# A first phase with five ring buffers, identity sums ahead of the broadcasts, and modulation rows on two engines

## What was changed

- Ahead of the groups of chunk 0 the list is ordered anew: 4 preps instead of 14 stand there, and the other preps are spread beside the groups; VectorE no longer takes any of them, GpSimd takes all.
- VectorE computes five of the first twelve blocks of the modulation (`vrow`): it accumulates products over the 8 tiles, and TensorE sums over partitions by matmuls with ones in `mod_cols`. The columns of four blocks share a PSUM bank and one copy (`late`).
- All five modulation buffers are loaded at the start, ahead of the constants.
- The ring holds five buffers for chunk 0 (the same memory, cut by 256 tokens) and four afterwards; in group n TensorE issues the identity sum of group n - 3 between the B and the C broadcast, instead of that of n - 2 behind them.
- Sums of the norms are issued in two parts; for the second norm of chunk 0 the first part covers six tiles and does not wait for the last ones. This norm is spread over 7 groups of chunk 1 instead of 11, and the other four groups go to pass 0.

```diff
+BY_VECTOR = [2, 4, 6, 9, 11]
+BY_TENSOR = [b for b in range(MOD_BLOCKS) if b not in BY_VECTOR]
+LATES = [range(MOD_EACH * n, MOD_EACH * (n + 1)) for n in range(3)] + [range(b, b + 1) for b in range(3 * MOD_EACH, MOD_BLOCKS)]
...
-RING, C_SLOTS, C_FIRST = 4, 3, 5
+RING, C_SLOTS = 4, 3
+RING_FIRST, C_FIRST = 5, 5
...
-LEAD = 11
+LEADS = [7] + [11] * (CHUNKS - 1)
...
+TAIL_FIRST = {0: [("sum", 0)], 1: [("sum2", 0)], 2: [("cen", i) for i in range(PAIRS)], 3: [("sq", 0), ("sq2", 0)], 4: [("rstd", 0)],
+              5: [("norm", 0), ("norm", 1), ("aff", 0), ("norm", 2), ("norm", 3), ("aff", 1)], 6: [("aff", 2), ("aff", 3)]}
...
-PREP_BEFORE = 14
-PREP_V = [i for i in range(PREP_BEFORE) if i % 2]
+PREP_BEFORE = 4
...
+    out = [("sum", 0, 0), ("sum2", 0, 0)] + row(0) + [("lprep",)] + cen(0, 0) + [("rowc", 0)] + row(1) + vrow(2) + [("rowc", 1)]
+    out += prep() + [("sq", 0, 0), ("sq2", 0, 0), ("consts",), ("col", 0), ("col", 1), ("col", 2)] + row(3) + vrow(4) + [("rowc", 3)]
+    out += prep() + [("rstd", 0, 0), ("col", 3)] + row(5) + [("rowc", 5)] + vrow(6) + [("late", 0), ("col", 4), ("col", 5)] + prep()
+    out += [("norm", 0, 0, q) for q in range(PAIRS)] + row(7) + [("rowc", 7), ("col", 6), ("col", 7), ("late", 1), ("mod", 0)] + row(8)
+    out += [("aff", 0, 0, q) for q in range(PAIRS)] + [("rowc", 8)] + vrow(9) + prep() + [("col", 8), ("proj", 0), ("col", 9)] + row(10)
+    out += [("xs", 0), ("lx", 1), ("rowc", 10), ("dt", 0, 0), ("dt", 0, 1)] + vrow(11) + [("sp", 0, 0), ("col", 10), ("col", 11), ("late", 2), ("mod", 1)]
+    out += [("ini", 0, 0), ("soft", 0, 0), ("sp", 0, 1), ("keep", 0, 0), ("soft", 0, 1), ("keep", 0, 1), ("first",)]
...
+        if n % NS == 3 and n > NS:
+            out.append(("evac", n // NS - 1))
         out += at.get(n, [])
         out += head(1, n - 3)
-        if n % NS == 2 and n > NS:
-            out.append(("evac", n // NS - 1))
...
-    for n in range(LEAD):
+    for n in range(LEADS[0]):
         out += [("grp", 1, n)]
...
+        def ring_of(c, n):
+            if c == 0:
+                at = n % RING_FIRST * 2 * CH[0]
+                return ring[:, :, :, :].rearrange("p r a t -> p (r a t)")[:, at:at + 2 * CH[0]].rearrange("p (a t) -> p a t", a=2)
+            return ring[:, n % RING, :, 0:CH[c]]
...
         def ring_free(engine, c, n):
-            before = group_id(c, n) - RING
-            if 0 <= before < GROUPS:
-                engine.wait_ge(pe_y, before + 1)
-            elif before >= GROUPS:
-                engine.wait_ge(g_add, before - GROUPS + 1)
+            if c == 0 and n >= RING_FIRST:
+                engine.wait_ge(pe_y, n - RING_FIRST + 1)
+            elif c == 1 and n < RING:
+                engine.wait_ge(pe_y, min(GROUPS, GROUPS - 2 + n))
+            elif c:
+                engine.wait_ge(g_add, group_id(c, n) - RING - GROUPS + 1)
...
+            def sum_split(k, c):
+                return ND - 2 if (k, c) == (1, 0) else ND // 2
...
                         if n + 2 <= GROUPS:
                             b_bcast(n + 2)
+                        if n >= 3:
+                            add_states(n - 3)
                         if n + 3 <= GROUPS:
                             c_bcast(n + 3)
-                        if n >= 2:
+                        if n + 1 == GROUPS:
                             add_states(n - 2)
...
+                elif kind == "vrow":
+                    b, i = p[1], BY_VECTOR.index(p[1])
+                    acc = macc[:, i % 2, :]
+                    dve.wait_ge(d_mod[b % MOD_SLOTS], (b // MOD_SLOTS + 1) * 16)
+                    if i >= 2:
+                        dve.wait_ge(pe_col, BY_VECTOR[i - 2] + 1)
+                    V.tensor_scalar(acc, modw[:, b % MOD_SLOTS, 0, :], vec[:, 3, 0:1], None, ALU.mult).then_inc(v_acc, 1)
+                    for k in range(1, ND):
+                        dve.wait_ge(v_acc, ND * i + k)
+                        V.scalar_tensor_tensor(out=acc, in0=modw[:, b % MOD_SLOTS, k, :], scalar=vec[:, 3, k:k + 1], in1=acc,
+                                               op0=ALU.mult, op1=ALU.add).then_inc(v_acc, 1)
```

More of the change, by code:

```diff
@@ L44, with late_of @@
 ROW_SLOTS = 4
+BY_VECTOR = [2, 4, 6, 9, 11]
+BY_TENSOR = [b for b in range(MOD_BLOCKS) if b not in BY_VECTOR]
+LATES = [range(MOD_EACH * n, MOD_EACH * (n + 1)) for n in range(3)] + [range(b, b + 1) for b in range(3 * MOD_EACH, MOD_BLOCKS)]
+def late_of(b):
+    return [b in late for late in LATES].index(True)
 PARTS = [(0, 7), (7, 14), (14, NH)]
@@ L120, in v_time @@
     return (n + 151) / 960
-LEAD = 11
-HEAD_AT = {17: [("sum", 0)], 19: [("cen", 0), ("cen", 1)], 20: [("cen", 2), ("cen", 3)], 22: [("sq", 0)], 24: [("rstd", 0)],
+LEADS = [7] + [11] * (CHUNKS - 1)
+HEAD_AT = {17: [("sum", 0)], 18: [("sum2", 0)], 19: [("cen", 0), ("cen", 1)], 20: [("cen", 2), ("cen", 3)], 21: [("sq", 0)], 22: [("sq2", 0)], 24: [("rstd", 0)],
            25: [("norm", 0), ("norm", 1)], 26: [("aff", 0), ("norm", 2), ("norm", 3)], 27: [("aff", 1), ("ini", 0)],
@@ L129 @@
         HEAD_AT.setdefault(33 + 3 * i + k, []).append((kind, i))
-TAIL_AT = {1: [("sum", 0)], 3: [("cen", 0), ("cen", 1)], 4: [("cen", 2), ("cen", 3)], 5: [("sq", 0)], 7: [("rstd", 0)],
+TAIL_AT = {1: [("sum", 0), ("sum2", 0)], 3: [("cen", 0), ("cen", 1)], 4: [("cen", 2), ("cen", 3)], 5: [("sq", 0), ("sq2", 0)], 7: [("rstd", 0)],
            8: [("norm", 0), ("norm", 1), ("aff", 0)], 9: [("aff", 1), ("norm", 2), ("norm", 3)], 10: [("aff", 2), ("aff", 3)]}
+TAIL_FIRST = {0: [("sum", 0)], 1: [("sum2", 0)], 2: [("cen", i) for i in range(PAIRS)], 3: [("sq", 0), ("sq2", 0)], 4: [("rstd", 0)],
+              5: [("norm", 0), ("norm", 1), ("aff", 0), ("norm", 2), ("norm", 3), ("aff", 1)], 6: [("aff", 2), ("aff", 3)]}
+WHOLE = ("sum", "sum2", "sq", "sq2", "rstd")
 def head(c, n):
@@ L136, in head @@
     for kind, i in HEAD_AT.get(n, []):
-        if kind in ("sum", "sq", "rstd"):
+        if kind in WHOLE:
             out.append((kind, 0, c))
@@ L148, in tail @@
 def tail(c, n):
-    return [(kind, 1, c) if kind in ("sum", "sq", "rstd") else (kind, 1, c, i) for kind, i in TAIL_AT.get(n, [])]
+    return [(kind, 1, c) if kind in WHOLE else (kind, 1, c, i) for kind, i in (TAIL_AT if c else TAIL_FIRST).get(n, [])]
 def weight(p):
@@ L166, in tail_pieces @@
     out = []
-    for n in range(LEAD):
+    for n in range(LEADS[c]):
         out += [(("grp", c + 1, n), 0)] if c + 1 < CHUNKS else [((None,), 3)]
@@ L176, in period_pieces @@
     out = []
-    for n in range(LEAD, GROUPS):
+    for n in range(LEADS[c], GROUPS):
         out.append((("grp", c + 1, n), 0))
@@ L187, with prep @@
 NPREP = len(PREP)
-PREP_BEFORE = 14
-PREP_V = [i for i in range(PREP_BEFORE) if i % 2]
+PREP_BEFORE = 4
 def first_pieces():
-    a, preps = MOD_EACH, iter(range(PREP_BEFORE))
-    def prep(n=1):
-        return [("prep", i) for _, i in zip(range(n), preps)]
+    preps = iter(range(PREP_BEFORE))
+    def prep():
+        return [("prep", next(preps))]
     def row(b):
[L199 to L214, removed]
@@ new lines, in row, with vrow, cen @@
+        return [("row", b), ("row2", b)] + ([("lmod", b + MOD_SLOTS)] if b + MOD_SLOTS < 3 * MOD_EACH else [])
+    def vrow(b):
+        return [("vrow", b)] + ([("lmod", b + MOD_SLOTS)] if b + MOD_SLOTS < 3 * MOD_EACH else [])
+    def cen(k, c):
+        return [("cen", k, c, q) for q in range(PAIRS)]
+    out = [("sum", 0, 0), ("sum2", 0, 0)] + row(0) + [("lprep",)] + cen(0, 0) + [("rowc", 0)] + row(1) + vrow(2) + [("rowc", 1)]
+    out += prep() + [("sq", 0, 0), ("sq2", 0, 0), ("consts",), ("col", 0), ("col", 1), ("col", 2)] + row(3) + vrow(4) + [("rowc", 3)]
@@ L215, in first_pieces @@
+    out += [("ini", 0, 0), ("soft", 0, 0), ("sp", 0, 1), ("keep", 0, 0), ("soft", 0, 1), ("keep", 0, 1), ("first",)]
+    a = MOD_EACH
     at = {}
@@ L222, in first_pieces @@
         for k, kind in enumerate(("row", "row2", "rowc", "col", "late")):
-            at.setdefault(5 + 4 * j + max(0, k - (k > 1)), []).append((kind, b))
+            at.setdefault(5 + 4 * j + max(0, k - (k > 1)), []).append((kind, late_of(b) if kind == "late" else b))
         at.setdefault(j if j < MOD_SLOTS else 7 + 4 * (j - MOD_SLOTS), []).append(("lmod", b))
@@ L227, in first_pieces @@
     last, done = 62, PREP_BEFORE
-    out += prep(PREP_BEFORE)
     for n in range(GROUPS):
         out.append(("grp", 0, n))
+        if n % NS == 3 and n > NS:
+            out.append(("evac", n // NS - 1))
         out += at.get(n, [])
         out += head(1, n - 3)
-        if n % NS == 2 and n > NS:
-            out.append(("evac", n // NS - 1))
         while done < NPREP and done - PREP_BEFORE < (NPREP - PREP_BEFORE) * (n + 1) / last:
@@ L282, in free_at @@
             return place[("cen" if kind == "sum" else "norm", *item[1:], PAIRS - 1)]
-        return place[{"proj": ("xs", *item[1:]), "dt": ("keep", *item[1:]), "row": ("rowc", *item[1:]), "col": ("late", *item[1:])}[kind]]
```

(118 more changed lines are left out.)

## The computation

```python
mod = (silu(c) @ wmod).reshape(1, 6, 1, -1)          # wmod 1024 x 6144
sa, ca, ga, sb, cb, gb = (mod[:, i] for i in range(6))
ga, gb = (sign(g) * max(|g|, 0.25) for g in (ga, gb))
h = layernorm(x) * (1 + ca) + sa
xp = h @ x_proj_w.T                                   # dt_in (32), B (16), C (16)
dt = softplus(dt_in @ dt_proj_w.T + dt_proj_b)
# for each of 16 states: s[t] = exp(dt*A)[t] * s[t-1] + (dt*B*h)[t]
y = sum over states of s * C + D * h
x = x + ga * y
h = layernorm(x) * (1 + cb) + sb
hidden = silu(lora(h, gate)) * lora(h, up)            # 2752 wide
x = x + gb * lora(hidden, down)
```

## The kernel as it stood

| what | value |
|---|---|
| time, median of 3 runs | 2435.31 us (2433.21 to 2436.75) |
| profiled execution, own time | 2434.93 us |
| its span | 2432.9 us |
| busy: TensorE, VectorE, ScalarE, GpSimd | 86%, 59%, 59%, 63% |

### One profiled run, no edit

The page is one execution under the profiler, slowest core; times in us unless marked ns, Lnnn a source line. Parts: engine busy times, 40 slices in busy tenths (PEclk is TensorE's granted clock), DMA queues, the critical chain, the costliest instruction groups (busy, mean ns, idle before and its releaser), DMA issues.

```text
span 2432.9 us, 34736 instructions
## 1 busy us (share of the span) xinstructions
PE 2103.3 (86%) x11780; PEld 1889.0 (78%) x11780; DVE 1432.6 (59%) x2094; ACT 1432.4 (59%) x2803; POOL 1529.1 (63%) x953
## 2 busy tenths in 40 slices
PE   7477763877777988888999988999989999999999
PEld 4233322777767888877998978999979999999998
DVE  2475666666755777756777756777757776211111
ACT  4586765667756676656776646767656555433332
POOL 1476667888787686767786757776749898110100
PEclk9698866998988998999999999999999999999999
DMA  9676431667766666756666757676748778687785
GB/s 367 238 266 221 150 116 59 218 219 238 252 198 234 224 229 201 251 190 234 221 226 208 246 167 246 212 232 212 242 162 268 251 250 269 224 281 258 251 279 196
DMA packets 156031, 547.89 MB, mean 225 GB/s; under 512 B 17104, under 2 KB 29648, under 8 KB 152784
## 3 DMA queue, kind: packets, MB, share of 16 engines
q1 hardware_dynamic: 155856, 545.68, 66.9%
HBM read 498.32 MB, written 47.30 MB: 224 GB/s over the span
## 4 chain that ended last, share of the span: by engine, by line
PE 53%; DVE 15%; ACT 11%; issue 9%; POOL 6%; DMA 5%; SPq 1%; DVEq 0%; ACTq 0%; POOLq 0%
PE FP L715 42%; DVE ring L1118 7%; PE FP L619 4%; DVE ring L1006 3%; POOL ring L1235 3%; DMA raw<-w_gu 2%; DMA lo_scratch<-wlo 2%; ACT SC L784 2%; ACT whi L943 2%; PE FP L645 2%; POOL y L1207 1%; DVE FP L1093 1%; ACT sqb L903 1%; PE FP L603 1%; PE FP L739 1%
## 5 line engine op out<-in xcount | busy, mean ns | idle before, releaser
L1235 POOL TENSOR_TENSOR ring<-ring,c_row 128x736 f32<-128x736 f32 (+2 forms) x372 | 621.6, 1672 | 365.1 <-ACT hst L801 364.5
L715 PE MATMUL FP<-xhi,whi 128*128 128x368 f32 (+2 forms) x2160 | 709.2, 328 | 103.3 <-ACT dtb L908 24.3
L784 ACT ACTIVATE SC<-dtb,aneg 128x368 f32<-128x368 f32 (+2 forms) x768 | 409.6, 544 | 541.4 <-DVE ring L1118 537.3
L715 PE MATMUL FP<-xlo,whi 128*128 128x368 f32 (+2 forms) x2160 | 701.8, 325 | 0.0
L715 PE MATMUL FP<-xhi,wlo 128*128 128x368 f32 (+2 forms) x2160 | 701.8, 325 | 0.0
L1118 DVE TENSOR_TENSOR_SCAN ring<-SC,hst,ring 128x368 f32<-128x368 f32 (+1 forms) x640 | 579.2, 946 | 5.7 <-ACT SC L784 5.7
L1207 POOL TENSOR_TENSOR y<-y,ring 128x736 f32<-128x736 f32 (+1 forms) x320 | 555.2, 1735 | 13.9
L715 PEld LDWEIGHTS FP<-xhi,whi 128*128 128x128 f32 x2160 | 420.5, 195 | 116.3 <-ACT whi L943 65.0
L943 ACT ACTIVATE whi<-raw 128x1024 fp32r<-128x1024 f32 (+2 forms) x408 | 408.7, 1009 | 144.3 <-PE FP L739 71.0
L715 PE MATMUL FP<-hhi,whi 128*128 128x368 f32 (+5 forms) x1188 | 392.7, 331 | 69.7 <-POOL hlo L1256 42.9
L715 PEld LDWEIGHTS FP<-xlo,whi 128*128 128x128 f32 x2160 | 420.2, 195 | 0.2
(11 more groups left out here) (103 smaller groups left out, 2229.0 us busy)
## 6 DMA issues: line engine op xcount, KB each, us to landing
wlo<-lo_scratch SPq DMA_DIRECT2D x249, 576.0 KB, 4.4
raw<-w_gu SPq DMA_DIRECT2D x249, 512.0 KB, 5.0
raw<-w_dn SPq DMA_DIRECT2D x107, 448.0 KB, 4.2
wlo<-lo_scratch SPq DMA_DIRECT2D x91, 448.0 KB, 4.0
raw<-w_dn SPq DMA_DIRECT2D x53, 512.0 KB, 4.5
wlo<-lo_scratch SPq DMA_DIRECT2D x51, 512.0 KB, 4.1
raw<-w_gu SPq DMA_DIRECT2D x44, 576.0 KB, 4.8
lo_scratch<-wlo SPq DMA_DIRECT2D x44, 576.0 KB, 6.5
```

Source lines behind the costliest of these rows:

```text
L715: last = mm(out, w, x, start=(start and k == 0 and e == 0), stop=(stop and k == n - 1 and e == 2))
L784: A(decays(c, n, a), tile_of(dtb, c, i), ACT.Exp, scale=aneg[:, i * NS + s:i * NS + s + 1]).then_inc(a_da[a], 1)
L1235: G.tensor_tensor(buf, buf, over_pair(c_of(k)), ALU.mult).then_inc(g_hc, 1)
```

## Expected

It took the DMA engines as the limit up to the first group, then VectorE's wait for identity sums; 34 + 38 + 1 = 73 us less gave 2362 us, set to 2368 us, range 2338 to 2402.

## On the chip

Run time went down by 1.6%.

The changed kernel takes 2394.91 us (median of 4, 2391.11 to 2402.57) against 2436.03 us: 0.9837 of the time before (95% interval 0.9815 to 0.9859), 41 us less. The time lies inside the predicted range, but only 41 of the 67 us forecast came.

What follows compares the result with a forecast made beforehand.

Steps and rivals of the forecast that it cites:

- The start of the groups: Ahead of chunk 0's groups: ten weight splits and five modulation rows leave, so the first group starts at 70 us, 34 us less.
- The groups: In chunk 0's groups: five buffers and the earlier sum cut VectorE's 75.5 us wait for identity sums, gaining 38 us.
- The ten splits in the groups: Among chunk 0's groups: ten more weight splits, 2.41 us of GpSimd each, add 24 us of GpSimd work.
- The second norm: Behind chunk 0's groups: norm moved up four groups, first sum early; 14 us less before the first pass, net about 1.
- The price of the four groups: In the first pass: four moved groups add a product and an addition of about 1.6 us each, 13 us more.
- The rival way: Whole kernel: groups keep pace, splits cost 24 us, moved groups 13, only 30 saved ahead; 2442 us, chance of slower 0.04.
- the 6 us taken off in advance: Whole kernel: forecast raised from 2362 to 2368 us because such gains seldom come in full.

## Afterwards

### Why the prediction was right in its range and wrong on the groups

The main cause of the 41 us: the 64 groups (scan steps) of chunk 0 begin earlier (first scan at 77.1 us, 104.6 before), and the second norm, the one behind that scan, takes less of the time ahead of the first FFN pass (39.8 us, 54.5 before). The 64 groups themselves take 266.1 us, 263.3 before, and the passes 7 us more, so that the profiled execution is 32 us shorter.

**The start of the groups: right in what moved, 34 us forecast and 27.5 measured; the price went by a limit that holds only in part.** The prediction held that split weights stand ahead of the groups. They do: before, six splits lay between the first product of chunk 0 (86.2 us) and the next (104.0 us), three of them on VectorE, two of which waited for stores to DRAM (3.44 and 5.67 us). With ten splits put back ahead of the groups in the changed kernel they got going 20 us later (5.4 us for the first scan and one wait of 14.5 us), and the kernel took 2409.39 us. With all modulation rows back on TensorE the first scan came 6.1 us later. So the parts came to 20 and 6 us; 27 for the splits and thus 7 for the rows were forecast, and the forecast first group at 70 us was 7 us too early. The 27 us were priced as traffic, with the DMA engines as the limit up to the first group. Three windows of the kernel before show that limit only up to the affine step (the last three figures are clock, DMA share and GB/s):

```profile
0.00:61.00 61.00, 48.24 (x219) 25.22 (x220) 14.01 (x38) 24.74 (x43) 8.59 (x8) 1.00 0.95 367
61.00:86.00 25.00, 15.85 (x78) 7.86 (x76) 8.35 (x23) 10.96 (x27) 3.09 (x2) 0.85 0.59 197
86.00:104.00 18.00, 1.65 (x4) 0.86 (x3) 4.91 (x4) 8.19 (x14) 8.21 (x3) 0.50 0.59 208
```

The affine step came only 2 us sooner; 25 of the 27.5 us were gained behind it, where the DMA engines had been 0.59 busy. There the splits cost a chain of waits between ScalarE, GpSimd, VectorE and single transfers, and that its price came near the traffic of ten splits is luck.

**The groups: wrong, 38 us less forecast, 2.8 more measured.** The step that failed is that five buffers and the sum ahead of the C broadcast cut the loop in which VectorE idles until an identity sum is done, the matmul that adds up a group's states and frees its ring buffer. That idle time was 75.5 us before and 71.0 after. The fifth buffer lets a product wait for the sum of five groups back instead of four, but the changed order issues each sum one group later; the sum that frees a buffer stands in the same piece as before of the list that TensorE works through in order, two groups ahead. Only the C broadcast between them left the loop: TensorE's wait ahead of the C broadcasts fell from 29.3 to 6.0 us, while its wait ahead of the B broadcasts rose from 52.7 to 68.5. Two runs show it: with four buffers and the old order put back, the groups took 270.3 us, so ring and order gave 4 us there; with five buffers and the sum issued one group sooner, the idle time for sums fell from 71.0 to 8.2 us.

**And the wait was not worth its length.** Had the loop really been cut, the 38 us would still not have come: with the sum sooner, 48.0 us came back as waiting for B broadcasts, and the groups took 257.9 us, 8 less. So the prediction's count of half of the idle time as gain was too high in any case. A part of the new wait was due to ScalarE's copies of C, on which the B broadcasts depend: with those copies also issued ahead of the decays and the state copy, it fell to 34.6 us, the groups took 251.7 us and the kernel 2383.91 us. In most of what was left (30.8 us) TensorE was at work, mainly on modulation rows, norm sums and projections that stand in its list between the groups; whether moving these would shorten the groups was not tried.

**The ten splits in the groups: right in kind, too dear.** 24 us of GpSimd time were named. GpSimd's busy time rose by 23.2 us, but the groups lost only 9 (with the ten splits out of them they took 257.3 us, one wait of 14.5 us at their start left aside). GpSimd was busy 192.91 and ScalarE 197.83 of 266.1 us, so both had idle time for them.

**The second norm: right ahead of the first pass, wrong in it.** 14 us less were forecast behind the groups, and 14.7 came. The price of the four groups of the next chunk that were moved into the first pass was put at 13 us, by the work they bring to GpSimd. Pass 0 grew by 6.4 us, pass 1 shrank by 3.1; with the norm as before, the two passes together were 2.8 us shorter and the kernel took 2406.54 us, 12 us more. A GpSimd busy 70.73 of 80 us was not the limit of that pass: it did 74.58 in the same stretch afterwards.

**The rival way, slower at 2442 us,** asked for groups that keep their pace and a start only 30 us sooner. Both came (27.5 us at the start; the granted clock in the groups was 0.79 before and after, though no run shows that the clock held them). But the splits cost 9 us and not 24, the moved groups about 3 and not 13, and the change was faster all the same. The rival's sum also left out the 14 us saved ahead of the first pass; with them it gives 2428 us.

**The range: met in part by luck.** What was missed in the groups (41 us) was in part made up by the norm (about 10 us) and by the 6 us taken off in advance, and the rest fell into a range that reached 34 us above the likeliest time; the slowest of the four runs, 2402.57 us, lay at its edge.

Open: the profiled execution tells of 32 of the 41 us; 3.8 us of the rest can lie in its passes 2 to 5, which were that much longer than before, and where the others lie was not seen. What holds the groups at 252 us once both waits are shorter was not settled. Undone one at a time, the splits, the rows, the norm and the ring cost 14, 10, 12 and 11 us, each uncertain by some 8 to 10 us (from the intervals of the two ratios). The parts add up to 47 us, but that sum is uncertain by more than 20 us, so it does not show that nothing else gained.

### What to carry to other kernels

Before counting a further buffer as slack, write down for each wait which instruction ends it and in which piece of that engine's list it stands, before and after: a buffer more and a release one step later cancel out. An idle time put down to one releaser is an upper bound for the gain, since another wait may be just behind it; look at what the releaser does during that idle time (here TensorE was at work for 67.8 of 71.0 us, and hardly waiting) before taking half of it. And an engine that is busy nine tenths of a stage need not be its limit: the trial is what the stage does when that engine gets more work.

### What the runs showed of the hardware

VectorE's part of the modulation rows was slowed by GpSimd. The timeline of the kernel after (start us, us, engine line op out<-in):

```profile
33.03 3.09 POOL L1267 TENSOR_TENSOR wlo<-raw,whi 128x1152 fp32r<-128x1152 f32 x1 [0.47 <-ACT whi L854]
...
33.57 2.70 DVE L1094 TENSOR_SCALAR macc<-modw,vec 128x256 f32<-128x256 f32 x1
...
36.31 5.84 DVE L1097 SCALAR_TENSOR_TENSOR macc<-modw,vec,macc 128x256 f32<-128x256 f32 x7
...
38.08 2.75 POOL L1267 TENSOR_TENSOR wlo<-raw,whi 128x1152 fp32r<-128x1152 f32 x1 [1.95 <-ACT whi L854]
...
43.92 0.35 DVE L1094 TENSOR_SCALAR macc<-modw,vec 128x256 f32<-128x256 f32 x1
44.31 3.61 DVE L1097 SCALAR_TENSOR_TENSOR macc<-modw,vec,macc 128x256 f32<-128x256 f32 x7
```

The same instruction took 0.35 us alone and 2.70 us when it began under a split on GpSimd: it ended at 36.27 us, 0.15 us after the split. The seven that follow it took 3.61 us alone and 5.84 us with a split in between; the one that began 0.3 us into that split took 2.73 us. The two delays add up to 4.6 us ahead of the columns that TensorE waited for (6.41 us of idle time before L643). The Trainium skill, "SBUF — State Buffer", section "SBUF: two separate sides", says that GpSimd shares a pair of ports by an exclusive lock with those instructions of VectorE that run in a two-port mode or have two inputs in SBUF, so that the later instruction waits for the whole of the earlier. The 2.70 and 2.73 us agree.
